# Cross attention and a product-key layer of experts: two engines of the gather stage go from straight code to a loop, with eight groups of buffers for nine

### Which function is being tuned?

```python
# x: (2, 2048, 512); 32 tiles of 128 tokens, D = 512
x = x + xattn(layernorm(x), ctx, ctx, mask, ...)      # 16 heads, 77 keys
n = layernorm(x)
q = batchnorm(n @ w_q)                                # 2 * 8 * 128 columns
sim = einsum('pbnhd,hkpd->pbnhk', q, keys)            # 128 keys a half
sx, ix = top_k(sim[0], 8); sy, iy = top_k(sim[1], 8)
all_scores = sx[..., :, None] + sy[..., None, :]      # 64 pairs a head
scores, pk = top_k(all_scores, 8)                     # 8 experts a head, 64 a token
indices = take_along_axis(ix * 128 + iy, pk)
h = gelu(einsum('bnd,bnhkd->bnhk', n, down_embed[indices]))
out = einsum('bnhk,bnhkd->bnd', softmax(scores) * h, up_embed[indices])
return x + out
```

### Which lines change?

TensorE and Pool take tiles 0 and 1 in straight code, the middle ones in a loop with two tiles in its body (up to tile 29 for Pool, 27 for TensorE), and the last ones in straight code again. The groups of buffers are eight, so that a group's buffer depends on j alone, and the keys get a buffer of their own. Pool's wait on the semaphore `asked`, which its own engine raised for each gather, is gone. The waits in the loop compare with values computed in registers.

```diff
-GROUPS = SLOTS // HALF + 1
+GROUPS = SLOTS // HALF
...
-    more_rows = sb("more_rows", [P, HALF, 2 * D])
-    keys_sb = more_rows[:, :, :].rearrange("p s n -> p (s n)")[:, 0:QD]
-
-    def four(n):
-
-        g = n % GROUPS
-        return more_rows if g == GROUPS - 1 else rows[:, g * HALF:(g + 1) * HALF, :]
+    keys_sb = sb("keys_sb", [P, QD])
+
+    def four(j):
+
+        g = j % GROUPS
+        return rows[:, g * HALF:(g + 1) * HALF, :]
...
-    asked = sem("asked")
...
+    def run_in_loop(eng, step, tiles_at_end):
+
+        step(0, 0, 0, 3, True)
+        step(1, 1, 0, 3, False)
+        with eng.Fori(1, (NT - tiles_at_end) // 2) as half:
+            for par in range(2):
+                step(half * 2 + par, par, half, 3, False)
+        for t in range(NT - tiles_at_end, NT):
+            step(t, t % 2, t // 2, min(3, NT - 1 - t), False)
...
-            for n in range(NT * HALVES):
-                t, j = divmod(n, HALVES)
-                if j % (HALVES // 2) == 0:
-                    wait(pool, "idx_done", t * 2 + j // (HALVES // 2) + 1)
-                if n >= GROUPS:
-                    wait(pool, "up_done", n + 1 - GROUPS)
-                if n == 4:
-                    pool.wait_ge(ev["raw_done"], NQ)
-                if n == 6:
-                    pool.wait_ge(ev["amat_done"], NM)
-                pool.sem_inc(issued, 1)
-                for k in range(HALF):
-                    at = j * HALF + k
-                    if n * HALF + k > 1:
-                        pool.wait_ge(asked, n * HALF + k - 1)
-                    gather = pool.indirect_dma_start(
-                        four(n)[:, k, :], None, table[:, :],
-                        bass.IndirectOffsetOnAxis(ap=idx[:, t % 2, at:at + 1], axis=0),
-                        engine_sem=asked)
-                    if n == LAST:
-                        gather.then_inc(last_row_in[k], 16)
-                    else:
-                        gather.then_inc(row_in[n % GROUPS], 16)
+            def step(t, par, half, more, first):
+                for j in range(HALVES):
+                    if j % GROUPS == 0:
+                        pool.wait_ge(ev["idx_done"], t * 2 + j // GROUPS + 1)
+                    if not first or j >= GROUPS:
+                        pool.wait_ge(ev["up_done"], t * HALVES + j + 1 - GROUPS)
+                    if first and j == 4:
+                        pool.wait_ge(ev["raw_done"], NQ)
+                    if first and j == 6:
+                        pool.wait_ge(ev["amat_done"], NM)
+                    pool.sem_inc(issued, 1)
+                    for k in range(HALF):
+                        at = j * HALF + k
+                        gather = pool.indirect_dma_start(
+                            four(j)[:, k, :], None, table[:, :],
+                            bass.IndirectOffsetOnAxis(ap=idx[:, par, at:at + 1], axis=0))
+                        if more == 0 and j == HALVES - 1:
+                            gather.then_inc(last_row_in[k], 16)
+                        else:
+                            gather.then_inc(row_in[j % GROUPS], 16)
+
+            run_in_loop(pool, step, 2)
...
-            run(step)
+            run_in_loop(pe, step, 4)
```

More of the change, by code:

```diff
@@ L977, in products @@
             def products(t, par, j):
-                down = four(t * HALVES + j)[:, :, 0:D]
+                down = four(j)[:, :, 0:D]
                 return dve.tensor_tensor(
@@ L1203, in sums_of_products @@
                 for k in range(HALF):
-                    down = four(t * HALVES + j)[:, k, 0:D]
+                    down = four(j)[:, k, 0:D]
                     ins = act.activation(down, down, ACT.Copy, accum_out=hid[:, j % RING, k:k + 1])
@@ L1393, in rows_up @@
                     mm = pe.matmul(out_ps[:, par, :], diag[:, j % RING, k, :],
-                                   four(t * HALVES + j)[:, k, D:2 * D],
+                                   four(j)[:, k, D:2 * D],
                                    start=(j == 0 and k == 0),
```

### What does the profiler show before the change?

One profiled execution on the slowest core, in us unless ns is written; L12 is line 12 of the kernel. 1 busy time (PEld: TensorE's weight loads), 2 busy tenths in 40 slices (PEclk: granted clock), 3 DMA queues, 4 the chain that ended last, 5 costly groups with the idle time before them and its releaser, 6 DMA issues.

```text
span 3549.4 us, 36102 instructions
## 1 busy us (share of the span) xinstructions
PE 2921.4 (82%) x10310; PEld 1415.8 (40%) x10310; DVE 2385.9 (67%) x5229; ACT 1817.2 (51%) x5592; POOL 2147.1 (60%) x2224
## 2 busy tenths in 40 slices
PE   8999996888788778877788887888887778877867
PEld 6777673333333333333333333333333333333323
DVE  6888454776667666667666776676676666766755
ACT  3555204555455555555555555555555555554545
POOL 2555304666666666666666666666666666666665
PEclk9999998999899889999899998899999999998988
DMA  6212006999999999999999999999999999999997
GB/s 220 73 68 68 19 31 263 359 370 359 368 376 365 357 366 375 367 363 367 371 369 374 366 365 366 364 365 365 373 363 372 366 366 357 368 369 370 359 378 291
DMA packets 324861, 1133.07 MB, mean 319 GB/s; under 512 B 36331, under 2 KB 36971, under 8 KB 324024
## 3 DMA queue, kind: packets, MB, share of 16 engines
q0 software_dynamic: 294912, 1073.87, 79.1%
q1 hardware_dynamic: 29088, 56.41, 4.5%
q10 hardware_dynamic: 664, 0.50, 0.1%
HBM read 1113.87 MB, written 16.78 MB: 319 GB/s over the span
## 4 chain that ended last, share of the span: by engine, by line
PE 20%; ACT 18%; DVE 18%; issue 16%; another core or an unknown queue 15%; DVEq 0%; ACTq 0%
PE banks L1393 14%; ACT rows L1205 12%; DVE rows L980 5%; PE banks L1382 4%; DVE expert_diag L994 3%; DVE expert_top_s L895 2%; ACT expert_act_h L1211 2%; ACT expert_more_rows L1205 2%; DVE expert_top_i L903 2%; PE banks L1317 1%; DVE expert_coef L986 1%; DVE expert_best_i L926 1%; DVE expert_more_rows L980 1%; ACT L1211 1%
## 5 line engine op out<-in xcount | busy, mean ns | idle before, releaser
L795 POOL DMA_INDIRECT rows<-in_table,expert_idx x1824 | 1730.8, 949 | 947.5 <-issue 414.8
L1393 PE MATMUL banks<-rows,expert_diag 128*128 128x512 f32 x3640 | 1760.2, 632 | 506.7 <-DVE expert_diag L994 303.7
L1205 ACT ACTIVATE rows<-rows 128x512 f32<-128x512 f32 x1820 | 1121.2, 617 | 801.2 <-DVE expert_coef L986 392.0
L1393 PEld LDWEIGHTS banks<-rows,expert_diag 128*128 128x128 f32 x3640 | 720.1, 202 | 1496.4 <-issue 1049.3
L980 DVE TENSOR_TENSOR rows<-rows,banks 128x2048 f32<-128x2048 f32 x455 | 1036.3, 2278 | 8.7 <-issue 4.7
L986 DVE TENSOR_TENSOR expert_coef<-expert_act_h,expert_prob 128x4 f32<-128x4 f32 x511 | 81.4, 159 | 861.7 <-remote 511.8
L1382 PE MATMUL banks<-amat,expert_xnT 128*128 128x512 f32 x992 | 468.3, 595 | 5.4 <-issue 2.8
L994 DVE TENSOR_TENSOR expert_diag<-banks,expert_coef 128x512 f32<-128x512 f32 x511 | 347.3, 680 | 34.9 <-remote 25.5
L1205 ACT ACTIVATION_READ_ACCUMULATOR rows<-rows 128x1 f32 x1820 | 339.5, 187 | 0.1
L1211 ACT ACTIVATE expert_act_h<-expert_hid 128x4 f32<-128x4 f32 x511 | 105.0, 205 | 385.1 <-remote 281.6
L795 POOL DMA_INDIRECT expert_more_rows<-in_table,expert_idx x224 | 212.7, 950 | 127.1 <-issue 79.8
(11 more groups left out here) (133 smaller groups left out, 2082.6 us busy)
## 6 DMA issues: line engine op xcount, KB each, us to landing
rows<-in_table,expert_idx POOLq DMA_INDIRECT x1824, 6.7
attention_xT_t<-in_x_T SPq DMA_DIRECT2D x32, 256.0 KB, 3.0
attention_x_t<-in_x SPq DMA_DIRECT2D x32, 256.0 KB, 2.8
x_dram<-rows SPq DMA_DIRECT2D x32, 256.0 KB, 2.0
expert_x_t<-x_dram SPq DMA_DIRECT2D x32, 256.0 KB
out_y<-expert_x_t SPq DMA_DIRECT2D x32, 256.0 KB
rows<-in_w_q SPq DMA_DIRECT2D x4, 1024.0 KB, 5.6
rows<-in_w_qT SPq DMA_DIRECT2D x4, 1024.0 KB, 8.6
```

The source lines that it names most:

```text
L795: gather = pool.indirect_dma_start(four(n)[:, k, :], None, table[:, :], bass.IndirectOffsetOnAxis(ap=idx[:, t % 2, at:at + 1], axis=0), en ...
L1205: ins = act.activation(down, down, ACT.Copy, accum_out=hid[:, j % RING, k:k + 1])
L1393: mm = pe.matmul(out_ps[:, par, :], diag[:, j % RING, k, :], four(t * HALVES + j)[:, k, D:2 * D], start=(j == 0 and k == 0), stop=(j == HA ...
```

### How long did it take before?

| what | value |
|---|---|
| time, median of 3 | 3548.75 us (3542.64 to 3549.78) |
| profiled execution | 3551.22 us, span 3549.4 us |
| PE busy | 2921.4 us (82%) |
| DVE busy | 2385.9 us (67%) |
| POOL busy | 2147.1 us (60%) |
| ACT busy | 1817.2 us (51%) |
| queue of the gathers | 1073.87 MB, 79.1% of 16 engines over the span |
| 1500 to 2000 us | DMA share 0.96, 367 GB/s, granted clock 0.92 |

### What did the forecast say?

The prediction took the DVE-ACT round, not the gathers, to bound the middle of the gather stage; 3549 + 5 (one group less) + 30 (TensorE's loop) = 3584, less a few us for unfetched code: 3580 us, range 3510 to 3660.

### Faster or slower?

About level: a run takes 0.23% more time than it did.

The changed kernel took 3555.02 us (median of 21 runs, 3548.64 to 3563.18), beside 3547.21 us for the kernel before on the same chip (21 runs): 1.0023 of it, 95% interval 1.0016 to 1.0030, so 7.8 us slower. The forecast of slower was right, and 3555 lies in its range, but its step of some 31 us was four times the measured one.

A forecast was written before the change was run, and what follows sets the result against it.

The forecast's parts named there:

- step of some 31 us: Whole kernel: predicted slowdown, from 3549 us to 3580 us.
- One group less: Gather stage's buffers: rows asked for 5.7 us later would still be some 10 us early; cost about 5 us in all.
- TensorE in a loop: TensorE's middle tiles: each of 14 backward jumps adds a 4.5 us code wait, 63 us, about half (30 us) on the path.
- The forecast's other side: TensorE holds the whole loop body, saving its 80.4 us and half of DVE's 86.3 us; about 3505 us; faster: chance 0.25.
- Pool's loop, forecast as off the path: Pool's gathers: body stays long (128 gathers), so its 57 unnamed waits of some 4 us stay, off the path.
- Pool's own wait, forecast no gain: Pool's waits on its own engine's semaphore end before the 0.30 us gap, so removing them gains nothing on the path.
- DVE never waits for rows, so gathers don't bound the stage: Middle of gather stage: DVE's products idle only 8.7 us before 455 calls; Pool needs 5.0 us a group against about 5.7.

### Why the forecast had the right side and the wrong size

**The main cause.** The change made the kernel about 8 us slower (7.8 us between the medians), and two parts of it do that. One is the ring of buffers: eight groups in place of nine, and nothing else changed, took 1.0014 of the time before (+4.4 us, 1.6 to 7.3), and seven groups a further 5.4 us (2.6 to 8.3). Pool may ask for rows one group less ahead, and one group is 5.0 us on Pool. In the middle, while DVE still chooses experts, a tile took 93 us in either kernel and rows lay there 9.6 us early (14.1 us before), so the loss is hidden. In the last tile DVE takes 3.0 us a group, the landed rows run out, and DVE waited 15.5 us for them from 3460 to 3540 us, where it had waited for none. A single pair of profiles can't carry this alone, since executions of one kernel differ by 4 us and more; but in eight profiles the last tile's waits for rows were 0 and 8.0 us with nine groups, 14.8 to 19.1 us with eight and 22.4 us with seven, and the last two tiles took 177.7 us on average with nine groups and 182.5 us with eight. The other part is Pool's loop: the changed kernel with Pool alone put back into straight code was 5.3 us faster (2.1 to 8.6). Their sum, 9.7 us, agrees with the whole within the intervals.

**One group less, forecast "say 5 us in all".** The size was right, and in part by luck. The forecast only said that rows would still be 10 us early, which they were (9.6 us), and that this costs little; it worked the 5 us out from nothing, and where the cost comes from, the end of the stage, it did not say.

**TensorE in a loop, forecast +30 us: the step that failed.** It read TensorE's 18 waits without a named releaser (80.4 us), for which the profile finds no instruction that ended them, as code arriving late, added one of 4.5 us for each of 14 backward jumps (the loop has 13 passes, so 12 jumps back), and put half of the 63 us on the path. With TensorE's loop added to eight groups the time changed by +0.9 us (-2.6 to 4.5). The trace shows that the jump fetches nothing: from 912 to 3204 us, nearly the whole loop, TensorE's queue of code brought no packet, where the kernel before had 31. The count agrees. The kernel before has 20,974 recorded instructions of TensorE in 82 packets, 256 a packet, and 661 of them in 186 us, two tiles; thirteen passes are 8,593, or 33.6 packets, one pass is 2.6, and the packets went down by 31, from 82 to 51. The loop's body was fetched once and then held. Yet 25 unnamed waits, 124.2 us, lie in that very stretch, so they aren't waits for code. What they are the semaphores' records show: each of the 18 in the kernel before ended with the update that DVE's diagonals make, and the update stands 1.8 to 8.4 us behind the recorded end of that DVE instruction. (That they are more in the changed kernel, 28, says nothing of the loop: kernels with TensorE in straight code had 118 to 175 us of them on another chip.) The Trainium skill, "Runtime: NRT & Kernel Launch", section "Instruction fetch mechanics", says that a taken branch out of the current two pages forces a fetch before the engine goes on, and that there is no cache for instructions; the body here is 2.6 packets long, and TensorE's 31 packets fewer speak against that for it. The same section gives TensorE room for 2,048 instructions, which agrees with a body of about 700 being kept. The forecast's other side, the loop saving half of the waits for scores and so ending at 3505 us, fell with the same misreading.

**Pool's loop, forecast as off the path: wrong by 5 us.** It was argued that the body is long and its waits stay the same. With the loop and without, Pool's pauses in the middle of the stage came to 504 and 503 us and a group to 4.97 us; the time rose even so. Fourteen passes, some 500 further instructions for registers and branches, and Pool's code packets (16 fewer on the queue that brings it) are all that differs, and single executions, which scatter by 4 us and more, do not show which of them costs, nor where. This is left open.

**Pool's own wait, forecast no gain: right.** Without it, and with nine groups, the kernel took 0.9995 of the time (0.9986 to 1.0005).

**"DVE never waits for rows, so gathers don't bound the stage": right for the middle, wrong for the end.** Idle time summed over the whole run (8.7 us in 455 products) could not show how close the last tile was to its gathers: there DVE's group takes 3.0 us and Pool's 5.0 us.

### What carries over to other kernels?

The depth of a ring of buffers is paid where the consumer becomes faster than the producer, here in the last tiles: look there for what a buffer more or less is worth, and try one item's time on the producer as its price (here 5.0 us, measured 4.4 and 5.4 us). A wait without a named releaser isn't a wait for code until the times of the code packets say so: waits in a stretch without any packet are something else, and the semaphore's update beside the end of the instruction that makes it tells what. And a loop on an engine with idle time can still cost a few microseconds, which only many runs, not one profile, can show.

### What did the runs show of the hardware?

Semaphore updates that came late. In the kernel before, ACT's own chain shows it in the timeline (start us, us, ..., [idle <- releaser]); gelu waits only for the sum just ahead of it on the same engine:

```profile
1839.13 0.61 ACT L1205 ACTIVATE rows<-rows 128x512 f32<-128x512 f32 x1
1839.65 0.18 ACT L1205 ACTIVATION_READ_ACCUMULATOR rows<-rows 128x1 f32 x1
1847.80 0.21 ACT L1211 ACTIVATE expert_act_h<-expert_hid 128x4 f32<-128x4 f32 x1 [7.96 <-remote]
```

The recorded update of that semaphore stands at 1847.78 us, 8 us behind the end of the instruction that makes it; mostly gelu follows the sum by 0.03 us. TensorE's unnamed waits are of the same kind. From 700 to 3400 us this wait was over 1 us 71 times before (310.9 us in all) and 66 times after (314.4 us). It comes more often when gathers run at full speed: Pool had issued without a pause for about 20 us in the median when a late update was made, and for about 8 us when a prompt one was, and in the 6 us ahead some 670 gather packets had ended against some 540. The likely picture, which no run here tested, is that of a stage that throttles itself: unbroken gathers delay the updates, the chain from DVE to TensorE stalls, the ring fills, Pool pauses, and the updates are prompt again. It would explain that nine or eight groups run at one pace, 5.8 us a group in the middle of the stage in both kernels.

Second, the loops' code was held: 31 packets of 16 KB fewer for TensorE's thirteen passes, none of them started from 912 to 3204 us, and 16 packets of 8 KB fewer for Pool's fourteen (99 against 115 when Pool alone was put back; thirteen passes of 160 recorded instructions less are 16 packets of 128).
